# A graph recommender on one core: column sums through PSUM, Q on POOL, and a new order around propagation

### What is the reference?

```python
d_u = clip(1.0 + R.sum(axis=1), 1e-08) ** (-0.5)
d_i = clip(1.0 + R.sum(axis=0), 1e-08) ** (-0.5)
item_feats = item_feature_matrix @ feat_w + feat_b
fu = d_u[:, None] * user_emb
fi = d_i[:, None] * item_feats
support_u = d_u[:, None] * (fu + R @ fi)
support_i = d_i[:, None] * (fi + R.T @ fu)
user_out = support_u @ gcn_w + gcn_b
item_out = support_i @ gcn_w + gcn_b
return user_out @ item_out.T
```

### What does the change do?

The column sums of tiles 2 to 12 are built up by VectorE in two banks of PSUM, one tile at a time, and go to TensorE as one source; tiles 0, 1, 13, 14 and 15 go to it directly. The small constants and the item features are loaded behind more tiles of R. All of Q is made on POOL, and its transposes stand behind a propagation's products instead of ahead of them. The item roots come ahead of pair 7's on POOL. Aggregation 7 stands behind propagations 0 and 1, and score 0 behind propagation 2. Two float32 products warm TensorE up instead of ten in bfloat16.

```diff
-    LATE = TILES - 2
+    FIRST, LATE = 2, TILES - 3
-        zeros = sb("zeros", [P, 1], mybir.dt.bfloat16)
+        zeros = sb("zeros", [P, 1])
+        PB56 = ctx.enter_context(nc.psum_tensor("PB56", [P, 2, 512], f32))
+        grown = PB56[:, :, 0:HALF]
+        middle_sum = Y[:, 8 * ITEMS:9 * ITEMS]
...
 # SyncE
-            sp.dma_start(S[:, :], small).then_inc(s_small, 16)
             load(2)
             load(3)
+            sp.dma_start(S[:, :], small).then_inc(s_small, 16)
+            load(4)
+            load(5)
             sp.dma_start(FT[:, :], item_feat_T).then_inc(s_feat, 16)
-            for t in range(4, TILES):
+            for t in range(6, TILES):
                 load(t)
...
 # ScalarE
             propagated(1)
-            evict(0, 0)
-            evict(0, 1)
             propagated(2)
-            for j in (1, 2):
+            for j in range(3):
                 evict(j, 0)
                 evict(j, 1)
...
 # POOL
-            inverse_roots(PAIRS - 1)
             pool.wait_ge(s_cdeg, 1)
             nc.gpsimd.tensor_tensor(di[:, :], cdeg[:, :], half_neg[:, 0:CH], ALU.pow).then_inc(s_di, 1)
-            degrees_scaled(1)
+            inverse_roots(PAIRS - 1)
             pool.wait_ge(s_small, 16)
             pool.wait_ge(s_sdeg, 1)
             pool.wait_ge(s_duEW, PAIRS - 1)
-            biased(0, 4, 4)
+            biased(0, 0, 4)
+            biased(1, 4, 4)
+            degrees_scaled(1)
             pool.wait_ge(s_sdeg, 2)
             pool.wait_ge(s_duEW_last, 1)
-            biased(1, 8, 8)
+            biased(2, 8, 8)
...
 # VectorE
-            def pair_sum(j):
...
+            def added(t):
+                dve.wait_ge(s_R[t], 16)
+                dve.wait_ge(s_grown, t - FIRST - 1)
+                out = middle_sum.rearrange("p (b i) -> p b i", b=2) if t == LATE - 1 else grown
+                nc.vector.tensor_tensor(out, grown, R[:, t, :].rearrange("p (b i) -> p b i", b=2),
+                                        ALU.add).then_inc(s_grown, 1)
...
+            for t in (FIRST, FIRST + 1):
+                dve.wait_ge(s_R[t], 16)
+            nc.vector.reduce_sum(grown, R[:, FIRST:FIRST + 2, :].rearrange("p t (b i) -> p b i t", b=2),
+                                 AX.X).then_inc(s_grown, 1)
...
-            for t in range(4):
-                nc.vector.scalar_tensor_tensor(out=Q[:, t, :], in0=gb_row, scalar=sdeg[:, t:t + 1],
-                                               in1=duEW[:, t, :], op0=ALU.mult, op1=ALU.add).then_inc(s_Q, 1)
...
-            last = slice(TILES - 2, TILES)
-            dve.wait_ge(s_du, PAIRS)
-            nc.vector.tensor_tensor(duEW[:, last, :], ...
             (Z)
+            last = slice(TILES - 2, TILES)
+            dve.wait_ge(s_du, PAIRS)
+            nc.vector.tensor_tensor(duEW[:, last, :], ...
...
 # TensorE
             def users_own(j):
-                pe.wait_ge(s_EW, 2)
-                if j < 2:
-                    pe.wait_ge(s_Q, 2 * j + 2)
-                else:
-                    pe.wait_ge(s_QP, 1 if j < 4 else 2)
+                pe.wait_ge(s_Q, 1 if j < 2 else 2 if j < 4 else 3)
...
             def propagate(g):
...
                 for j in pairs:
-                    if j >= 2:
-                        users_own(j)
                     pe.wait_ge(s_RT[j], 16)
                 (the products)
+                for j in pairs:
+                    last = users_own(j)
                 last.then_inc(s_U_mm, 1)
...
-            for _ in range(10):
-                warm(4 * P)
+            warm(4 * P)
+            warm(4 * P)
+            pe.wait_ge(s_ones, 1)
+            column_sums_of_tile(0)
+            column_sums_of_tile(1)
             embed(0)
             embed(1)
+            aggregate(0)
             feature_weights()
-            pe.wait_ge(s_ones, 1)
-            column_sums_of_pair(0)
-            aggregate(0)
+            aggregate(1)
             features()
-            column_sums_of_pair(1)
-            aggregate(1)
+            aggregate(2)
             features_by_item()
-            for j in range(2, 6):
-                column_sums_of_pair(j)
-                aggregate(j)
+            aggregate(3)
+            aggregate(4)
+            column_sums_of_tile(TILES - 3)
+            aggregate(5)
             column_sums_of_tile(TILES - 2)
-            column_sums_of_pair(6)
+            column_sums_of_middle()
             column_sums_of_tile(TILES - 1)
             aggregate(6)
-            for j in range(2):
-                users_own(j)
-            aggregate(PAIRS - 1)
             item_scales()
             pe.wait_ge(s_Z, 1)
             propagate(0)
             propagate(1)
+            aggregate(PAIRS - 1)
+            propagate(2)
             score(0)
-            propagate(2)
             score(1)
             score(2)
```

More of the change, by code:

```diff
@@ L93, in lightgcn_scores @@
         U = sb("U", [P, PAIRS, P])
-        PB = [ctx.enter_context(nc.psum_tensor(f"PB{i}", [P, 512], f32)) for i in range(8)]
+        PB = [ctx.enter_context(nc.psum_tensor(f"PB{i}", [P, 512], f32)) for i in range(5)]
+        PB56 = ctx.enter_context(nc.psum_tensor("PB56", [P, 2, 512], f32))
+        PB += [PB56[:, 0, :], PB56[:, 1, :], ctx.enter_context(nc.psum_tensor("PB7", [P, 512], f32))]
+        grown = PB56[:, :, 0:HALF]
         B_U, B_G, B_X, B_CS, B_DI, B_XT = (0, 1), 2, 3, 4, 5, 7
@@ L105, in lightgcn_scores @@
         s_rsum, s_rdeg, s_du, s_duEW = (sem(f"s_{n}") for n in ("rsum", "rdeg", "du", "duEW"))
-        s_sdeg, s_bS, s_Q, s_QP = (sem(f"s_{n}") for n in ("sdeg", "bS", "Q", "QP"))
-        s_part, s_cs_mm, s_csum, s_cdeg = (sem(f"s_{n}") for n in ("part", "cs_mm", "csum", "cdeg"))
+        s_sdeg, s_bS, s_Q = (sem(f"s_{n}") for n in ("sdeg", "bS", "Q"))
+        s_grown, s_cs_mm, s_csum, s_cdeg = (sem(f"s_{n}") for n in ("grown", "cs_mm", "csum", "cdeg"))
         s_spread, s_duEW_last, s_XN = sem("s_spread"), sem("s_duEW_last"), sem("s_XN")
@@ L117, in lightgcn_scores @@
         block = ctx.enter_context(nc.Block())
-        def part(j):
-            return Y[:, (8 + j) * ITEMS:(9 + j) * ITEMS]
+        middle_sum = Y[:, 8 * ITEMS:9 * ITEMS]
         @block.sync
@@ L255, in biased @@
                 nc.gpsimd.tensor_tensor(Q[:, tiles, :], bS[:, tiles, :], duEW[:, tiles, :],
-                                        ALU.add).then_inc(s_QP, 1)
+                                        ALU.add).then_inc(s_Q, 1)
             for j in range(4):
@@ L292, in _ @@
                                       PB[B_U[k]][:, :].rearrange("p (j s h) -> p j s h", s=2, h=H)).then_inc(s_EW, 1)
+            for t in (FIRST, FIRST + 1):
+                dve.wait_ge(s_R[t], 16)
+            nc.vector.reduce_sum(grown, R[:, FIRST:FIRST + 2, :].rearrange("p t (b i) -> p b i t", b=2),
+                                 AX.X).then_inc(s_grown, 1)
             dve.wait_ge(s_fw_mm, 1)
             nc.vector.tensor_copy(FW[:, :], PB[B_X][:, 0:H + 1]).then_inc(s_fw, 1)
-            pair_sum(1)
+            added(4)
+            added(5)
             dve.wait_ge(s_X_mm, 1)
@@ L302, in _ @@
                                     FW[:, H:H + 1], None, ALU.add).then_inc(s_X, 1)
[L304 to L309, removed]
-            for t in range(4):
-                nc.vector.scalar_tensor_tensor(out=Q[:, t, :], in0=gb_row, scalar=sdeg[:, t:t + 1],
-                                               in1=duEW[:, t, :], op0=ALU.mult, op1=ALU.add).then_inc(s_Q, 1)
+            for t in range(6, LATE):
+                added(t)
             dve.wait_ge(s_cs_mm, 1)
@@ L318, in _ @@
             nc.vector.tensor_scalar(cdeg[:, :], csum[:, :, 0], 1.0, FLOOR, ALU.add, ALU.max).then_inc(s_cdeg, 1)
-            last = slice(TILES - 2, TILES)
-            dve.wait_ge(s_du, PAIRS)
-            nc.vector.tensor_tensor(duEW[:, last, :], EW[:, PAIRS - 1, :, :], du[:, last].unsqueeze(2)
-                                    .to_broadcast([P, 2, H]), ALU.mult).then_inc(s_duEW_last, 1)
             dve.wait_ge(s_di, 1)
@@ L329, in _ @@
                                     .to_broadcast([P, CH // 2, 2, H]), ALU.mult).then_inc(s_Z, 1)
+            last = slice(TILES - 2, TILES)
+            dve.wait_ge(s_du, PAIRS)
+            nc.vector.tensor_tensor(duEW[:, last, :], EW[:, PAIRS - 1, :, :], du[:, last].unsqueeze(2)
+                                    .to_broadcast([P, 2, H]), ALU.mult).then_inc(s_duEW_last, 1)
             dve.wait_ge(s_DI, 1)
@@ L368, in feature_weights @@
                 nc.tensor.matmul(PB[B_X][:, 0:H], fwT, WD[0:H, 0:H], start=True, stop=True, skip_group_check=True)
[L369 to L372, removed]
+                last = nc.tensor.matmul(PB[B_X][:, H:H + 1], WD, fb, start=True, stop=True, skip_group_check=True)
                 last.then_inc(s_fw_mm, 1)
@@ L394, in column_sums, with column_sums_of_middle @@
                     last.then_inc(s_cs_mm, 1)
-            def column_sums_of_pair(j):
-                pe.wait_ge(s_part, j + 1)
```

(25 more changed lines are left out.)

### Where does the old version spend its time?

One profiled execution on the slowest core, in us unless ns is written; L12 is line 12 of the kernel. 1 busy time (PEld: TensorE's weight loads), 2 busy tenths in 40 slices (PEclk: granted clock), 3 DMA queues, 4 the chain that ended last, 5 costly groups with the idle time before them and its releaser, 6 DMA issues.

```text
span 55.3 us, 1079 instructions
## 1 busy us (share of the span) xinstructions
PE 48.8 (88%) x403; PEld 25.8 (47%) x403; DVE 29.5 (53%) x42; ACT 28.1 (51%) x57; POOL 15.7 (28%) x35
## 2 busy tenths in 40 slices
PE   3998899989799999999999999999999999997000
PEld 1331885224233323635996365646654774961000
DVE  0004864969889889642499620394019608419100
ACT  4419107579999998630025610684049518339100
POOL 2000620262777686289995000000000000000000
PEclk9999999999999999999999999999999999999995
DMA  0699999999999999999999999999991699598991
GB/s 0 139 400 385 375 397 404 410 401 406 401 401 399 401 401 415 425 427 427 427 422 434 404 419 422 424 383 378 417 369 48 264 399 412 213 388 305 378 367 64
DMA packets 6052, 19.84 MB, mean 359 GB/s; under 512 B 800, under 2 KB 1696, under 8 KB 6048
## 3 DMA queue, kind: packets, MB, share of 16 engines
q1 hardware_dynamic: 5904, 19.59, 89.5%
q10 hardware_dynamic: 144, 0.19, 1.0%
HBM read 13.64 MB, written 6.14 MB: 358 GB/s over the span
## 4 chain that ended last, share of the span: by engine, by line
PE 63%; DMA 13%; SPq 6%; ACT 3%; DVE 3%; POOL 2%; issue 1%; POOLq 0%
PE PB L452 20%; PE PB L469 18%; PE PB L382 16%; DMA R<-ratings 13%; PE PB L391 5%; ACT Y L175 3%; DVE Y L349 3%; SPq L128 3%; PE PB L436 3%; POOL du L233 1%; PE PB L424 1%; SPq L137 1%; SPq L134 1%; SPq L133 1%; SPq L132 1%
## 5 line engine op out<-in xcount | busy, mean ns | idle before, releaser
L175 ACT ACTIVATE Y<-R 128x750 f32<-128x750 f32 x16 | 13.3, 829 | 6.8 <-DMA R<-ratings 6.3
L349 DVE TENSOR_SCALAR Y<-PB,du 128x375 f32<-128x375 f32 x16 | 9.7, 609 | 11.2 <-PE PB L469 10.8
L285 DVE TENSOR_REDUCE Y<-R 128x750 f32<-128x1500 f32 x7 | 12.0, 1717 | 6.0 <-DMA R<-ratings 6.0
L382 PE MATMUL PB<-R,duEW 128*64 128x375 f32 x64 | 11.9, 490 | 0.3 <-POOL duEW L239 0.3
L452 PE MATMUL PB<-RT,Z 128*64 128x128 f32 (+1 forms) x144 | 11.5, 311 | 0.0
L192 ACT ACTIVATE Y<-PB,du 128x375 f32<-128x375 f32 x16 | 9.2, 574 | 3.3 <-PE PB L469 2.8
L452 PEld LDWEIGHTS PB<-RT,Z 128*64 128x64 f32 x144 | 8.5, 137 | 2.0 <-issue 0.3
L186 ACT COPY U<-PB 128x128 f32<-128x128 f32 (+1 forms) x6 | 1.8, 302 | 12.3 <-PE PB L452 12.3
L469 PE MATMUL PB<-Vo,U 64*128 64x375 f32 x32 | 6.8, 501 | 0.0
L382 PEld LDWEIGHTS PB<-R,duEW 128*64 128x64 f32 x64 | 4.0, 135 | 5.7 <-issue 3.2
L469 PE MATMUL PB<-Vs,U 64*128 64x375 f32 x32 | 6.6, 488 | 0.0
(11 more groups left out here) (41 smaller groups left out, 26.6 us busy)
## 6 DMA issues: line engine op xcount, KB each, us to landing
RT<-ratings_T SPq DMA_DIRECT2D x8, 768.0 KB, 16.7
R<-ratings SPq DMA_DIRECT2D x16, 375.0 KB, 8.3
scores<-Y SPq DMA_DIRECT2D x6, 750.0 KB, 4.8
scores<-Y SPq DMA_DIRECT2D x5, 187.5 KB, 3.3
FT<-item_feat_T SPq DMA_DIRECT2D x1, 375.0 KB, 6.5
scores<-Y SPq DMA_DIRECT2D x1, 375.0 KB, 2.6
WET<-weights_emb_T SPq DMA_DIRECT2D x1, 320.0 KB, 4.0
WET<-weights_emb_T SPq DMA_DIRECT2D x1, 256.0 KB, 4.4
```

The costliest lines, as they stand in the source:

```text
L175: nc.scalar.activation(Y[:, t % 8 * ITEMS:(t % 8 + 1) * ITEMS], R[:, t, :], ACT.Identity, accum_out=rsum[:, t:t + 1]).then_inc(s_rsum, 1)
L285: nc.vector.reduce_sum(part(j), R[:, 2 * j:2 * j + 2, :].rearrange("p t i -> p i t"), AX.X).then_inc(s_part, 1)
L349: nc.vector.tensor_scalar(scores_out(j, x, 1), PB[SLOTS[n % 3][1]][:, 0:HALF], du[:, 2 * j + 1:2 * j + 2], None, ALU.mult).then_inc(s_Y[1], 1)
L382: last = nc.tensor.matmul(PB[B_G][H * b:H * b + H, 0:HALF], duEW[:, t, :], R[:, t, b * HALF:(b + 1) * HALF], start=(t == 0), stop=(t == TI ...
```

### How long did it take before?

| What | us |
|---|---|
| time, median of 2 runs | 57.98 (57.66 to 58.29) |
| profiled execution: time, span | 57.34, 55.3 |
| TensorE busy | 48.8 (88%) |
| VectorE, ScalarE, POOL busy | 29.5, 28.1, 15.7 |
| DMA from 7.0 to 26.5 | 409 GB/s |
| ScalarE starts on the last tile of R, after waiting for its load | 22.63 |
| scaled embeddings of pair 5 written (POOL, 20.25 + 0.40) | 20.65 |
| VectorE ends cdeg (23.80 + 0.17) | 23.97 |
| one sum in PSUM, 375 wide, VectorE | 0.55 |
| item scales (TensorE, chain of waits) | 0.64 |
| propagation 2 in the chain: transposes, products | 0.37, 2.74 |
| propagation 2 ends (31.83 + 2.74) | 34.57 |
| last score on TensorE ends (48.65 + 0.88) | 49.53 |
| pair 7: rdeg starts; du starts, takes (POOL) | 23.63; 23.93, 0.71 |
| last score evicted by VectorE (49.56 + 1.87) | 51.43 |

### Did it help?

The edit cost 2.4% of the run time.

The changed kernel takes 59.27 us (median of 11 runs, 58.84 to 60.52) against 57.77 us (10 runs) of the kernel before: a ratio of 1.0242 with a 95% interval of 1.0185 to 1.0299, that is 1.40 us of 57.77.

What follows compares the result with a forecast made beforehand. TensorE, without a pause from 14.94 to 49.53 us, was taken as the bound: its work and idle time after the last ratings tile. 0.65 + 0.45 - 0.3 = 0.8 us later, tail unchanged, gave 58.6 us, range 57.7 to 59.4.

Steps and rivals of the forecast that it cites:

- The first idle time: TensorE idle from 24.7 to 25.35 us, some 0.65 us, as aggregation 7 and Q's two transposes go behind.
- 0.3 us of its own waiting: On TensorE behind propagation 2, score 0 loses 0.3 us of waiting and ends at 35.3 us.
- The sum: TensorE's end of score 0: 0.65 + 0.45 - 0.3 = 0.8 us later than before.
- propagations 0 and 1 with their own transposes: On TensorE after item scales: propagation 0 from 26.0 to 27.3 us, then transposes 0.4 and propagation 1 1.3.
- the wait for Q: TensorE's second wait, 0.45 us, after propagation 0, for Q from POOL at about 27.8 us.
- The early stage: Loads set the pace; fewer column sums only open gaps, last sums end near 23.3, 0.95 us adds near 21.5.
- the tail is unchanged: Everything after score 0 stays as before, so only the 0.8 us ahead of it counts.
- The steps from 27.8 us on: TensorE: transposes 0.4, propagation 1 1.3, aggregation 1.45, propagation 2 with transposes 3.1, then score 0, to 35.3 us.
- The likeliest of the three outcomes: Whole kernel's time within 2% of the kernel before, chance 0.70.
- the slower outcome: Whole kernel slower by over 2%, chance 0.23.
- The cause named as the strongest way there: VectorE's serial adds in PSUM take 1.2 us or more and hold the column sums, for 59.5 us; no separate chance.

### Why was the prediction right in its range and missed a cause?

**The main cause is the new order on TensorE, in a kernel that makes Q late on POOL.** With pair 7's roots, aggregation 7 and score 0 put back, and all the rest of the change left in, the kernel took 58.20 us (1.0073 of the kernel before, 1.0034 to 1.0111) where the whole change took 59.27 (1.0242): 0.98 us of the 1.40. From aggregation 6 to the last score TensorE needed 27.50 us before the change, 28.51 with it, and 27.42 with the order back. That the late Q belongs to the cause is shown for TensorE only: with the same order on the kernel before, where VectorE made the Q of pairs 0 and 1 and their transposes stood ahead of the item scales, that stretch stayed at 27.47 us. The time rose to 58.31 us all the same (1.0102). Why was not settled; its traced run, of 58.11 us, began aggregation 6 later by 0.43 us, behind a load of R that landed late.

**The prediction's reading of that stretch held, with sizes off.** It said that aggregation 7 had filled TensorE while the items' roots were made, that TensorE would stand idle without it, and that it would then wait again for the first Q behind the item roots and pair 7's roots on POOL.
- The first idle time was predicted as 0.65 us and measured as 0.70, the second as 0.45 and 0.31. Score 0, which was to lose 0.3 us of its own waiting, took 1.37 us instead of 1.65.
- The sum was predicted as 0.8 us and measured as 1.01. The term that was too small is propagations 0 and 1 with their own transposes: put at 3.0 us, they took 3.47 without the wait for Q (30.02 - 26.24 - 0.31), where before the transposes had taken 0.40 and the products 2.75. With the order put back, and so without any wait there, they still took 3.39 us. So most of this comes with the place of the transposes, now behind each propagation's products.
- The wait for Q was not the lever that it looked like: with the first Q made ahead of the item roots the wait was gone and the time still 59.31 us. Beside POOL's work the clamp ahead of the item roots took 0.38 us instead of 0.17, and TensorE waited 0.91 us for the item roots instead of 0.70.

**The early stage was right.** Fewer column sums did not bring the end of the sums forward (23.48 us instead of 23.32), and the adds in PSUM took 0.945 us (estimated as 0.95) and ended at 21.73, in time. A miscount had no effect: the nine groups of column sums became six, five tiles and the middle sum, and not five.

**The step that failed is "the tail is unchanged".** From the last score to the end of the span it was 4.6 us before and 5.6 in the changed kernel's trace. The last stores went at one DMA engine's 20 to 30 GB/s for 1.05 us. Three transfers of 0.02 MB on the instruction queue bring pages of TensorE's instructions during the run, and the third fell at 48.5 us among these stores (43.0 us before the change). With 110 waits added to TensorE's stream alone, so that this page was fetched at 45.0 us, the end fell back to 4.6 us; with the order put back it fell from 5.3 to 4.6 us when the page moved from 47.0 to 42.5. With 38 added waits, which left the page at 48.0 and 47.5 us, the end stayed at 5.6 and 5.5 us. That the late page makes the slow end is thus shown in the traces, one of each kernel; what it costs in time is not, because the two kernels with the earlier page also began aggregation 6 later, by 1.06 and 1.03 us, mostly behind loads of R that landed later. The 0.42 us that the kernel with its order back is still slower fit the slow end, and are an argument only.

**Score 0 is not shown to be a part of the tail.** Moved back, with aggregation 7 already back, it brought the kernel from 58.50 to 58.20 us, with overlapping intervals. In the traces TensorE's stretch fell by 0.22 us, as score 0 covered a wait of 0.35 us for an eviction, and the end was 5.3 us both times.

**Range and chances.** 58.6 us was predicted and 59.27 measured, inside the range of 57.7 to 59.4. The steps from 27.8 us on, with score 0 at 1.65 less 0.3, add up to 35.4 us and not to 35.3, which is the 0.8 us later. But 0.8 us on the 57.98 us known then are 58.8; no step gives the 0.2 us less, and it is luck that the same sum on 57.77, the median of ten runs, comes to 58.6. That the range held without a longer tail in it is luck in part too. The likeliest of the three outcomes, within 2%, did not come at the median: 1.0242 lies above, and its interval, 1.0185 to 1.0299, on both sides of 2%, so that the runs do not decide between it and the slower outcome, which had been given 0.23. The cause named as the strongest way there (adds of 1.2 us that hold up the sums) did not occur.

### What carries over to other kernels?

Before a block of work is moved off a waiting point, ask what fills that engine instead. Here 1.45 us of aggregation covered a chain of VectorE and POOL that a reordering by 0.4 us on POOL could not shorten enough, and a wait that is taken away by more work on a neighbour engine can come back as a longer step there. And look at the last microsecond of the DMA rate when an instruction stream changes its length: a slow end at one engine's rate, with a transfer of the instruction queue ahead of it, is a cost that no compute engine's timeline shows.

### What did the runs show of the hardware?

- The instruction queue moves three pages of 0.02 MB in this kernel, each as one packet: the 11.5% of 16 engines over 0.5 us at 48.5 us in the changed kernel are 0.92 us of one DMA engine. Adding instructions to TensorE alone moved all three pages (from 23.5, 34.0 and 48.5 us to 17.0, 30.5 and 45.0). The Trainium skill, "Runtime: NRT & Kernel Launch", section "Instruction fetch mechanics", says that a sequencer fetches its stream by its own DMA queue in blocks of 16 KiB, 256 instructions, and that this is mostly hidden. The three pages of 0.02 MB for 2 x 403 products and weight loads, by the page's figure an estimate of 3.1 blocks, agree, and the slow end of 1.05 us shows where it is not hidden.
- Loads of R may meet a page in the same way. The first page came at 15.0, 17.0, 18.0 and 20.0 us in four of the ten traces, while R was being loaded; in three of them ScalarE waited for a load soon after: 0.86 us up to 17.88, 1.52 us up to 20.21 and 0.66 us up to 22.63. In the six traces whose first page came at 22.0 us or later it waited for none behind 14 us. No run tested whether the page is the cause.
- With the late page SyncE's issues of two stores took longer: 2.49 us from 48.70 us in the changed kernel, and 1.38 us from 48.19 in the kernel with its order put back and 110 waits added to TensorE, whose page had come earlier. Over the ten traces the two issues took 2.18 to 2.62 us where the page came at 47.0 us or later, and 1.36 to 1.38 us where it came by 45.0. What held them is not shown. The rows are from SyncE's timeline of these two kernels:

```profile
48.70 2.49 SPq L158 DMA_DIRECT2D scores<-Y  x2
```

```profile
48.19 1.38 SPq L158 DMA_DIRECT2D scores<-Y  x2
```

- A wait for a flag that is long set is not free on TensorE: with 40 such instructions behind the warm-up, whose issue began at 0.90 us, the first column sum started at 5.35 us instead of 4.61, and its engine stood idle 0.73 us ahead of it, so each took at most 4.45 / 40 = 0.11 us.
- In the changed kernel with the same 40 instructions TensorE then waited 1.40 us for a load of the weights (busy 0.87 us of the 2.90 between 4.70 and 7.60), and the granted clock of the stretch from 7.60 to 11.10 was 0.54, close to the lower of its two levels; the embeddings took 3.55 us there and 2.54 in the changed kernel. With the order put back and the same padding the weights came earlier (busy 2.12 us of the 2.90), the clock stayed at 1.00 and the embeddings took 2.02 us, so the added waits alone do not bring the clock down.
